# Layer four of an LSTM stack taken chain by chain, and two normalisations moved to POOL

### What is the reference?

```python
h = relu(layernorm(x)); x = x + L0(h)     # gated graph messages:  x1
h = relu(layernorm(x)); x = x + L1(h)     # SemGCN, three masks:   x2   (reads "h1")
h = relu(layernorm(x)); x = x + L2(h)     # two GCN products, then four LSTM layers: x3
h = relu(layernorm(x)); x = x + L3(h)     # graph attention        (reads "h3")

# inside L2, h is [graphs, 128 nodes, 128]
for p in range(1, 5):                     # layer p: windows of p nodes, p LSTM steps each
    nw = 128 // p
    wins = h[:, :nw * p].reshape(graphs * nw, p, 128)
    last = lstm_last(Wih[p-1], Whh[p-1], bih[p-1], bhh[p-1], wins)
    h = h.at[:, arange(nw) * p + p - 1].set(last)

# inside L3
Wh = h @ W; e = leaky_relu(Wh @ a1 + (Wh @ a2).T); e = where(adj == 0, -inf, e)
out = softmax(e) @ Wh
```

### Which lines change?

Layer four (`4.x`) leaves the stage `pair` and becomes a stage `last` that runs once for each of four chains, with gates in half banks as in layer two; a cell is 128 columns wide, and the input products cover two phases (256 columns). The copy of H into phases (`H`, `L`) for layer four is done for each chain. The normalisations of h1 and h3 move from ScalarE to POOL as one subtract-and-multiply for each graph, without the ReLU, which the next copy takes. The epsilon and the negated mean of all normalisations are POOL calls (`va`, `ng`) in place of VectorE's `ve`. All start times in `PLAN` are new, and so is the order of every engine.

```diff
-              "pair": [(p, s) for p in range(3, MAX_SKIP + 1) for s in range(p)]}
+              "pair": [(3, 0), (3, 1), (3, 2)],
+              "last": [(MAX_SKIP, s) for s in range(MAX_SKIP)]}
...
-        "act": ["h0", "hT", "tanh", "u1", "h1", "h1H", "z0", "z1", "z2", "z3", "h2"],
-        "dve": ["st0", "ag0", "ve0", "gz", "g", "e", "u", "x1", "st1", "ag1", "ve1", "h1L", "x2", "st2", "ag2", "ve2"],
-        "pool": ["rs0", "nb0", "rs1", "nb1", "rs2", "nb2"],
+        "act": ["h0", "hT", "tanh", "u1", "h1H", "z0", "z1", "z2", "z3", "h2"],
+        "dve": ["st0", "ag0", "gz", "g", "e", "u", "x1", "st1", "ag1", "h1L", "x2", "st2", "ag2"],
+        "pool": ["va0", "ng0", "rs0", "nb0", "va1", "rs1", "h1", "va2", "ng2", "rs2", "nb2"],
...
-            "h": (127745, 128185, 134693, 135840), "hT01": (135133, 138337, 141449, 143850),
+            "h": (119715, 133366, 125217, 129500), "hT01": (127433, 138148, 130828, 134896),
...
+                if what == "va":
+                    pool.wait_ge(*after(stage, "dve", c, "ag" + tag))
+                    g.tensor_scalar(ve[c][:, 0, :], mv[c][:, :, 1], EPS, None, ALU.add).then_inc(done, 1)
+                if what == "ng":
+                    pool.wait_ge(*after(stage, "dve", c, "ag" + tag))
+                    g.tensor_scalar(ve[c][:, 1, :], mv[c][:, :, 0], -1.0, None, ALU.mult).then_inc(done, 1)
...
+            def normed(dst, src, stage, c, tag, done, graphs=range(GB)):
+                pool.wait_ge(*after(stage, "pool", c, "rs" + tag))
+                for b in graphs:
+                    ins = g.tensor_scalar(dst[c][:, b, :], src[c][:, b, :], mv[c][:, b, 0:1], rs[c][:, b:b + 1],
+                                          ALU.subtract, ALU.mult)
+                ins.then_inc(done, 1)
...
-    a(flat(hH[c]), flat(h[c]), ACT.Copy).then_inc(done, 1)
+    a(flat(hH[c]), flat(h[c]), ACT.Relu).then_inc(done, 1)
...
-    a(ahT[c][:, b0:b0 + 2, :], as_b(R[c])[:, b0:b0 + 2, :], ACT.Copy).then_inc(done, 1)
+    a(ahT[c][:, b0:b0 + 2, :], as_b(R[c])[:, b0:b0 + 2, :], ACT.Relu).then_inc(done, 1)
...
+            def last(step, c, done):        # ScalarE
+                p, s, what = int(step[0]), int(step[2]), step[3:]
+                at, n = f"{p}.{s}", GB * (P // p)
+                if what == "tc":
+                    act.wait_ge(*after("last", "dve", c, at + "c"))
+                    a(tc[c][:, 0:n], c2[c][:, 0:n], ACT.Tanh, scale=0.5).then_inc(done, 1)
+                    return
...
+            def last(step, c, done):        # TensorE, recurrent products
+                pe.wait_ge(*after("last", "dve", c, f"{p}.{s - 1}h"))
+                at_0 = s % 2 * n
+                places = [(which, half_bank[which][:, at_0:at_0 + n]) for which in {"rig": (I, G), "rfo": (F, O)}[what]]
+                recurrent_products(places, WhhT[:, p - 2, :], hs[c][:, 0:n]).then_inc(done, 1)
...
             def att(step, c, done):
                 if step == "h":
-                    pe.wait_ge(*after("pair", "dve", c // 2, "4.3h"))
+                    pe.wait_ge(*after("last", "dve", c, "4.3h"))
```

More of the change, by code:

```diff
@@ L41 @@
 LSTM_STEPS = {"lstm": [(1, 0), (2, 0), (2, 1)],
-              "pair": [(p, s) for p in range(3, MAX_SKIP + 1) for s in range(p)]}
+              "pair": [(3, 0), (3, 1), (3, 2)],
+              "last": [(MAX_SKIP, s) for s in range(MAX_SKIP)]}
 def lstm_names(stage):
-    pe, act, dve = [], [], []
+    pe, act, dve = [], [], ["H", "L"] if stage == "last" else []
     for p, s in LSTM_STEPS[stage]:
@@ L62, in lstm_names @@
         dve += ([at + "ig", at + "fc"] if s else []) + [at + "c", at + "h"]
-        if last and p < MAX_SKIP:
+        if last and stage == "lstm":
             dve += [at + "H", at + "L"]
@@ L71 @@
     "const": {
[L72 to L77, removed]
+        "pe": ["warm0", "colsum", "warm1"],
+        "act": ["t0", "semH", "t1", "t2", "W1H", "W2H", "Wg0H"],
+        "dve": ["identb", "warm", "half", "ebH", "colsum", "in0", "identr", "in1", "out0", "a_in", "out1", "ebL",
+                "a_out", "gb", "W4H", "W3H", "gbO", "gbIF", "w2", "w1", "w2r", "maskb", "w2b", "w1r"],
+        "pool": ["ones", "zero", "ident", "sem1", "sem0", "dg", "r0", "onesb", "r1", "semL", "W4L", "W2L", "Wg0L",
+                 "W1L", "W3L"],
     },
@@ L87 @@
     "pair": lstm_names("pair"),
+    "last": lstm_names("last"),
     "att": {
         "pe": ["h", "hT01", "hT23", "wh01", "wh23", "z", "aT01", "aT23", "num01", "num23"],
[3 rows of a table removed]
[3 rows of a table added]
     },
@@ L96 @@
 STAGES = tuple(STEPS)
-TIMES = {"const": 1, "front": CHAINS, "gcn": CHAINS, "lstm": CHAINS, "pair": CHAINS // 2, "att": CHAINS}
+TIMES = {"const": 1, "front": CHAINS, "gcn": CHAINS, "lstm": CHAINS, "pair": CHAINS // 2, "last": CHAINS, "att": CHAINS}
 PLAN = {
@@ L104 @@
         "const": {
-            "warm1": (1305,), "colsum": (6400,), "warm0": (6622,),
+            "warm0": (2232,), "colsum": (6400,), "warm1": (6622,),
         },
         "front": {
[4 rows of a table removed]
-            "sem": (34693, 31813, 41772, 47513),
[4 rows of a table added]
+            "sem": (28992, 35568, 47557, 42901),
         },
         "gcn": {
-            "q": (45708, 40884, 53132, 61110), "w0": (51282, 46596, 57200, 67778), "w1": (54020, 50394, 59521, 71161),
-            "w2": (56312, 52244, 63060, 75023),
+            "q": (40039, 46669, 56340, 52243), "w0": (41983, 50437, 59706, 55422), "w1": (45781, 53131, 65026, 58116),
+            "w2": (51355, 57228, 66970, 60623),
         },
         "lstm": {
[5 rows of a table removed]
[5 rows of a table added]
         },
         "pair": {
[7 rows of a table removed]
+            "3.0xig": (85507, 91850), "3.0xfo": (87288, 93700), "3.1xig": (87752, 97335), "3.1xfo": (88677, 98260),
+            "3.1rig": (89603, 99186), "3.1rfo": (90726, 100310), "3.2xig": (92775, 102828), "3.2xfo": (94163, 103753),
+            "3.2rig": (95088, 104679), "3.2rfo": (96212, 105802),
+        },
+        "last": {
[5 rows of a table added]
         },
         "att": {
[5 rows of a table removed]
[5 rows of a table added]
         },
@@ L143 @@
         "const": {
-            "t0": (11840,), "t1": (16610,), "semH": (17033,), "Wg0H": (17954,), "t2": (25293,), "W1H": (31622,),
-            "W2H": (32154,),
+            "t0": (9046,), "semH": (12396,), "t1": (14708,), "t2": (21046,), "W1H": (24331,), "W2H": (33521,),
+            "Wg0H": (39804,),
         },
         "front": {
[6 rows of a table removed]
[5 rows of a table added]
         },
         "gcn": {
-            "qH": (46798, 41974, 54222, 64033), "y0": (52662, 47715, 58488, 69121),
-            "hin": (57402, 53334, 67499, 76113),
+            "qH": (41129, 47759, 57512, 53333), "y0": (45002, 51557, 62211, 57015),
+            "hin": (52445, 58318, 68060, 61713),
         },
         "lstm": {
[7 rows of a table removed]
[7 rows of a table added]
         },
         "pair": {
[9 rows of a table removed]
[4 rows of a table added]
+        },
+        "last": {
[10 rows of a table added]
         },
         "att": {
[5 rows of a table removed]
[4 rows of a table added]
         },
@@ L188 @@
         "const": {
-            "warm": (750,), "half": (5729,), "in0": (6400,), "out0": (7796,), "colsum": (7932,), "out1": (8666,),
-            "in1": (8870,), "ebH": (9075,), "a_in": (9278,), "identr": (9482,), "a_out": (9619,), "identb": (9823,),
-            "ebL": (9960,), "gb": (23565,), "w2": (29767,), "gbO": (29971,), "w2r": (32993,), "w1": (37024,),
-            "gbIF": (37492,), "W4H": (39578,), "W3H": (48568,), "maskb": (71520,), "w2b": (73826,), "w1r": (88419,),
+            "identb": (1476,), "warm": (1612,), "half": (5348,), "ebH": (6400,), "colsum": (6824,), "in0": (7028,),
[3 rows of a table added]
         },
         "front": {
[7 rows of a table removed]
[6 rows of a table added]
         },
         "gcn": {
-            "qL": (47431, 42607, 54856, 64666), "y1": (55463, 51484, 62063, 73219),
-            "hinL": (58035, 53968, 68793, 77539),
+            "qL": (41762, 48676, 58146, 53966), "y1": (47864, 54574, 66116, 59206),
+            "hinL": (53078, 60421, 68848, 62347),
         },
         "lstm": {
[6 rows of a table removed]
[6 rows of a table added]
         },
         "pair": {
[7 rows of a table removed]
+            "3.0c": (87653, 95000), "3.0h": (88913, 96061), "3.1ig": (92097, 101531), "3.1fc": (92629, 102213),
+            "3.1c": (93169, 102753), "3.1h": (94379, 103813), "3.2ig": (97433, 107023), "3.2fc": (98115, 107705),
+            "3.2c": (98655, 108245), "3.2h": (99715, 109521),
+        },
+        "last": {
[8 rows of a table added]
         },
         "att": {
[6 rows of a table removed]
[6 rows of a table added]
         },
@@ L234 @@
         "const": {
-            "zero": (750,), "ones": (912,), "ident": (7379,), "r0": (12453,), "dg": (14941,), "onesb": (15416,),
```

(166 more changed lines are left out.)

### What did one profiled run look like?

How to read it: one execution, slowest core, us unless ns; L and a number is a source line. 1 busy time by engine, 2 the same in 40 slices (tenths; PEclk the granted TensorE clock), 3 DMA queues, 4 the chain that set the end, 5 groups by cost and what they waited for, 6 DMA issues and landing times.

```text
span 164.7 us, 2615 instructions; the slowest of 8 cores (163.1 to 164.7 us)
## 1 busy us (share of the span) xinstructions
PE 149.3 (91%) x833; PEld 117.8 (72%) x833; DVE 120.3 (73%) x392; ACT 116.1 (71%) x286; POOL 31.0 (19%) x55
## 2 busy tenths in 40 slices
PE   6889989999999999999999999899999963689990
PEld 2356546689897888978989887787767852547790
DVE  3468999889543646668986788882966669939894
ACT  3457898997872686789699586485548557787980
POOL 1336366084414510000000000000000003430000
PEclk9999999999999999999999999999999999969999
DMA  3589810000000000000000000000000000000035
GB/s 98 122 197 220 236 41 0 7 0 2 4 0 0 0 2 4 0 0 0 0 4 0 2 0 0 4 0 0 2 0 4 0 0 0 0 0 0 0 97 162
DMA packets 7225, 4.98 MB, mean 30 GB/s; under 512 B 811, under 2 KB 6316, under 8 KB 7212
## 3 DMA queue, kind: packets, MB, share of 16 engines
q1 hardware_dynamic: 7212, 4.81, 11.4%
HBM read 3.76 MB, written 1.05 MB: 29 GB/s over the span
## 4 chain that ended last, share of the span: by engine, by line
PE 67%; DVE 12%; ACT 10%; POOL 3%; DMA 2%; issue 2%; SPq 1%; DVEq 0%; POOLq 0%
PE bank L1003 14%; PE bank L956 7%; PE bank L997 7%; PE bank L989 7%; PE bank L991 6%; PE bank L944 4%; ACT h L790 4%; PE bank L1115 3%; POOL rs L513 3%; ACT z L830 3%; DMA xin<-in_x 2%; PE bank L964 2%; PE bank L894 2%; PE bank L978 2%; PE bank L1123 2%; PE bank L983 2%
## 5 line engine op out<-in xcount | busy, mean ns | idle before, releaser
L830 ACT ACTIVATE z<-bank,gb 128x256 f32<-128x256 f32 (+2 forms) x78 | 37.0, 522 | 12.2 <-PE bank L1003 9.1
L1003 PE MATMUL bank<-e,WhhT 128*128 128x256 f32 (+1 forms) x112 | 28.7, 401 | 1.6 <-DVE e L707 1.5
L1003 PEld LDWEIGHTS bank<-e,WhhT 128*128 128x128 f32 x112 | 20.5, 190 | 6.5 <-DVE e L707 2.3
L513 POOL TENSOR_TENSOR rs<-ve,half 128x4 f32<-128x4 f32 x16 | 16.4, 1022 | 39.2 <-DVE ve L616 39.2
L790 ACT ACTIVATE h<-x,nb,rs 128x128 f32<-128x128 f32 x48 | 19.9, 490 | 4.8 <-POOL nb L516 4.7
L989 PE MATMUL bank<-hH,WihH 128*128 128x256 f32 (+1 forms) x56 | 19.7, 362 | 0.1
L991 PE MATMUL bank<-hH,WihL 128*128 128x256 f32 (+1 forms) x56 | 18.2, 334 | 0.0
L997 PE MATMUL bank<-hL,WihH 128*128 128x256 f32 (+1 forms) x56 | 15.6, 336 | 0.3 <-DVE hL L697 0.3
L525 POOL MEMSET wh<- 128x4 f32 x4 | 0.3, 107 | 72.5 <-DVE e L690 72.5
L989 PEld LDWEIGHTS bank<-hH,WihH 128*128 128x128 f32 x56 | 10.6, 188 | 2.0 <-ACT z L830 0.9
L956 PE MATMUL bank<-mats,z 128*128 128x128 f32 x96 | 11.8, 279 | 0.0
(11 more groups left out here) (138 smaller groups left out, 337.7 us busy)
## 6 DMA issues: line engine op xcount, KB each, us to landing
xin<-in_x SPq DMA_DIRECT2D x8, 128.0 KB, 5.2
WihT<-in_wih_t SPq DMA_DIRECT2D x1, 1024.0 KB, 11.3
out<-xin SPq DMA_DIRECT2D x8, 128.0 KB, 1.9
WhhT<-in_whh_t SPq DMA_DIRECT2D x1, 768.0 KB, 8.9
mats<-in_sem_gcn_w SPq DMA_DIRECT2D x1, 320.0 KB, 9.4
graph_t<-in_graph SPq DMA_DIRECT2D x1, 256.0 KB, 5.0
rows_bc<-in_rows SPq DMA_DIRECT2D x1, 192.0 KB, 6.3
attW<-in_att_w SPq DMA_DIRECT2D x1, 64.0 KB, 7.1
```

Source lines behind the costliest of these rows:

```text
L513: g.tensor_tensor(rs[c][:, :], ve[c][:, 0, :], half[:, :], ALU.pow).then_inc(done, 1)
L830: return a(dst, src, ACT.Tanh, bias=gb[:, p - 1, which:which + 1], scale=(1.0 if which == G else 0.5) * (1.0 if p == 1 else 0.5))
L1003: ins = mm_(dst, weights[:, which * P:(which + 1) * P], x_, start=False, stop=True, skip_group_check=True)
```

### What were the times without the change?

| what | value |
|---|---|
| time before, median of 2 runs | 166.62 us (166.59 to 166.64) |
| the profiled execution's own time | 166.38 us |
| its span on the slowest core | 164.7 us (all cores 163.1 to 164.7) |
| PE busy / weight loads | 149.3 us (91%) / 117.8 us (72%) |
| DVE busy | 120.3 us (73%) |
| ACT busy | 116.1 us (71%) |
| POOL busy | 31.0 us (19%) |
| the chain that ended last | PE 67%, DVE 12%, ACT 10%, POOL 3% |
| L690, DVE cell update, 128x256, 98 to 165 us | 424 ns |

### Faster or slower?

Change in run time: +6.3%.

The changed kernel takes 177.33 us (175.98 to 178.88, 11 runs) against 166.64 us: 1.063 times the time before, 95% interval 1.059 to 1.067 (the ratio is taken over the fast runs of both kernels alone, so it is not quite the quotient of the two medians). That is 10.7 us slower, where 5.5 us less was forecast. The profiled execution of the changed kernel took 179.15 us, above all 11 of those runs, so its trace is used for where the time lies, and the sizes are taken from the repeated runs.

The account below looks back on a forecast made before the run. No engine bounds the whole kernel; TensorE is busy until 128 us, then starves. Gains of 5 us idle time, 1 us clock and 1.5 us front, less about 2 us for ScalarE, make 5.5 us less: 161.1 us, range 158.3 to 164.0.

Parts of the forecast that it names:

- a 128x128 call with tensors took 0.46 us, so about 1.9 us for four as a bound: POOL's path for h1 and h3: four normalising calls take at most about 1.9 us, against 1.95 us for ScalarE's four.
- POOL is free at those times: Normalising h1 and h3: POOL has room for the calls taken from ScalarE, so the path is about even.
- The way to the other side: POOL's two-scalar call takes over 1 us, fixed engine orders pass the delay on, 168.5 us; slower by over 2%: chance 0.03.
- 2.5 us late: In the slower outcome, the delay of each h1 and h3 if POOL's call takes over 1 us rather than 0.46.
- The forecast gain of 5.5 us: Whole kernel: 5.5 us less, giving 161.1 us; chance 0.85 for faster by over 2%.
- of about 10 us of TensorE's idle time behind 128 us I expect 5 to go: Tail, layer four and attention: four overlapping chains and an earlier first attention remove 5 us of TensorE's idle time.
- ScalarE's extra calls: Layer four: 38 calls of 470 ns become 76 of half width, 27.4 us for 17.9, 9.5 us more.
- Freeing the front: Front: the normalising calls of h1 leave ScalarE, which gains 1.5 us.
- the lower clock: TensorE's lower granted clock, seen at 0.84 between 140 and 148 us after waiting, is not met: 1 us gained.

### Why was the prediction wrong?

The prediction was 161.1 us; the kernel took 177.33 us.

**The main cause is the length of POOL's normalising call, paid almost in full.** The changed kernel makes h1 (the normalised input of the SemGCN layer) and h3 (that of the attention) with 32 POOL calls (subtract and multiply by two scalars per partition, 128x128 fp32) of 871 ns, 27.5 us in all. With h1 and h3 put back on ScalarE and all else of the change kept, the kernel took 168.17 us instead of 177.33. With every second of these calls left out it took 163.53 us: 13.9 us of POOL's time less, 13.8 us of the kernel's. The kernel before, with nothing but this move, took 181.08 us instead of 166.3. That 13.9 and 13.8 agree so closely is in part chance, since the clock has a share in the second: the profiled core's granted clock was 0.97 on average in the changed kernel and 1.00 with half the calls left out, and the same 929 matmuls kept TensorE busy for 155.0 us and 148.4 us.

**The step that failed: "a 128x128 call with tensors took 0.46 us, so about 1.9 us for four as a bound".** This priced a chain's normalisation on POOL by a row of another form. That was no bound. The tensor-by-tensor call reads two tensors and the new call only one, so it looked like an upper limit; it measured 871 ns on average, and 3.1 to 3.6 us for seven of the eight groups of four (4.1 us for the last). The normalisation that was to be even with ScalarE's 1.95 us is thus some 1.2 to 1.6 us longer for each chain in those seven. The GPSIMD Engine Reference of the Trainium skill, section 4.1, puts one-input elementwise work on GpSimd at roughly line rate, against two-input work at half of VectorE's speed. Here it was the other way round: 871 ns for the one-input call (with two operations and two scalars for each partition; 670 ns with constants) and 464 ns for the two-input call of the same shape, and the measurement decides. Its note in section 3.1, 4497 ns for a two-input call of 2048 columns, agrees with this case's tensor-by-tensor rows: 464 ns for 128 columns and, in the row below, 1271 ns for 512 are 2.1 ns per further column, which would make about 4.5 us for 2048 (an estimate).

```profile
L506 POOL TENSOR_TENSOR WihL<-WihT,WihH 128x512 fp32r<-128x512 f32 x4 | 5.1, 1271 | 0.0
```

**"POOL is free at those times" was true of each call and false of the queue.** POOL adds the epsilon of one chain, takes its inverse root (`rs`, 1.04 us) and makes its four calls, about 5 us in all, before it takes the next chain. Four chains make 20 us, in a stretch in which the other engines need the tiles sooner: from 140 to 160 us POOL was busy 18.28 of 20 us. In the front the queue is looser: POOL's work on the four h1 takes 18.6 of the 24.0 us from 24.4 to 48.4 us, and it waits for VectorE between some of the chains. Kept on ScalarE, h1 alone gives 6.6 us back and h3 alone 3.8 us. I had asked only how long one chain's path becomes, not how often POOL can serve.

**The way to the other side had the right mechanism and the wrong size.** The prediction did name a slower outcome, with a chance of 0.03: POOL's call with two scalars takes over 1 us, each h1 and h3 comes 2.5 us late, 168.5 us in the end. The calls took less than that, 0.87 us, and the kernel 177.3 us. The failed term is "2.5 us late" for each of h1 and h3, once: the lateness adds up over the chains of a stage. With half of the calls left out each group of four was only 1.7 us shorter, and the kernel took 13.8 us less, about eight times that for the four chains of both stages.

**The forecast gain of 5.5 us was at most half there, and not where it was put.** With POOL's normalisation cut to half, near the length that the plan of start times has for it, the kernel was 2.8 us faster than before, not 5.5; with the whole normalisation on ScalarE it was 1.9 us slower. The term "of about 10 us of TensorE's idle time behind 128 us I expect 5 to go" was too large: of the last 36.7 us TensorE was idle 9.8 us in the kernel before, 6.5 us with half of POOL's calls left out, 8.1 us with the normalisations on ScalarE, and 10.6 us in the changed kernel. Layer four by chains does bring the first chain out sooner: from the last chain's x2 (the input of the LSTM part) to the first chain's x3 (its output) it took 73.3 us in each of the last three of these kernels and 80.9 us before. The last chain gains little or nothing by it: to its x3 it took 86.9, 89.5 and 89.6 us, in the same order, against 89.1 us.

**ScalarE's extra calls were priced right one by one, and cost a little less in sum.** 76 half-width calls were put at 27.4 us, 9.5 us more than before. With the gates at 371 to 374 ns and the cell's tanh at 319 ns they came to 27.4 us, count times mean, and to 25.0 us of busy time, since they overlap a little. With both normalisations kept on ScalarE its busy time became 122.4 us, from 116.1, so 6.3 us more, and the kernel was 1.2% slower than before. ScalarE's share of the chain that ended last was 18% there, where it was 10% before, which suggests that it needs relief in this order; no run shows that by itself.

**Freeing the front gave nothing.** The prediction counted 1.5 us for taking h1 off ScalarE. The last chain's x2 came at 63.83 us against 53.92 us, at 57.43 us with both normalisations on ScalarE, and at 55.73 us with half of POOL's calls left out: no sooner than before in any run. Nor was the lower clock avoided, for which 1 us was counted: it was 0.80 on average from 160 to 177 us, after TensorE had waited for POOL (14.82 of 20 us busy from 140 to 160), and 0.91 from 40 to 60 us, after TensorE had worked 16.59 of the 20 us from 20 to 40. TensorE's 929 matmuls took 155.0 us in the changed kernel and 150.9 us with both normalisations on ScalarE, so about 4 us of TensorE's time go with the lower clock (an estimate: not all of it need be on the path).

What stays open: with both normalisations on ScalarE 1.9 us of the loss remain, and how much of that is layer four, how much the new order and how much epsilon on POOL was not taken apart. In that kernel's trace 3.5 us are lost at the last x2 (57.43 against 53.92 us). Part of that may be the execution and not the kernel: the first sum into x1 came at 16.54 us in the trace of the kernel before and at 18.55 us in that of the same kernel with h1 and h3 on POOL, though the two are the same up to there.

### What carries over to other kernels?

A call is priced by a row of its own form: a two-input call of an engine is no bound for its one-input call with scalars. Where one engine is to serve several interleaved chains, multiply its time for one chain by the number of chains and set that against the stretch in which they all need it; an engine that is idle in most of the span can still be the one that sets a stage. When the price of one call is doubtful, a run that leaves out every second one tells what it is worth.

### What was not expected of the hardware?

POOL's subtract-and-multiply on 128x128 fp32 took 871 ns with two scalars per partition and 670 ns with two constants, while its tensor-by-tensor call of the same shape took 464 ns, and a one-operation call on 128x4 took 231 ns. So time that does not grow with the columns seems to be the smaller part: from 4 to 128 columns it rises by 0.44 us even with constants (with two operations against one, so the two rows differ in that too).

The same call is not always the same length. POOL's groups of four in the front of the changed kernel (start, length, what):

```profile
32.77 3.56 POOL L545 TENSOR_SCALAR h<-x,mv,rs 128x128 f32<-128x128 f32 x4
...
45.30 3.13 POOL L545 TENSOR_SCALAR h<-x,mv,rs 128x128 f32<-128x128 f32 x4
```

VectorE was busy 7.64 us in the window of 30 to 40 us and 4.93 us in that of 40 to 50 us. Two of the calls of the first group can be seen singly, with all that VectorE did in that stretch (34.3 to 36.4 us):

```profile
34.41 1.14 POOL L545 TENSOR_SCALAR h<-x,mv,rs 128x128 f32<-128x128 f32 x1
...
35.54 0.79 POOL L545 TENSOR_SCALAR h<-x,mv,rs 128x128 f32<-128x128 f32 x1
...
34.20 1.14 DVE L675 SCALAR_TENSOR_TENSOR u<-h,gg,u 128x128 f32<-128x128 f32 x4
```

Beside VectorE's calls with two inputs from SBUF, the tiles h and u, POOL's call took 1.14 us, and with VectorE idle 0.79 us. Over all cores of this execution, the 49 calls during which VectorE did nothing took 0.79 us on average, and the longest of the others 1.35 us. The GPSIMD Engine Reference of the Trainium skill, section 8, says that POOL shares its interfaces to SBUF with VectorE and contends with its instructions in a 2-port mode or with two SBUF inputs. The trace agrees as far as these calls go; no run here kept VectorE quiet to show it. Sharing is the smaller part in any case: undisturbed the call is still 0.79 of its 0.87 us.
